# Row maxima folded into the queries instead of a second score product, with copies and slot rows moved to other engines

### What does this kernel compute?

```python
x = x + attention(layernorm(x), ctx, ctx)     # q, k, v with biases; softmax over 128 keys, scale 1/sqrt(16)
h = layernorm(x)
gate = softmax(h @ Wg + bg); top 2 of 8, renormalised
x = x + sum_e combine_w[e] * (gelu(h @ W1[e] + b1[e]) @ W2[e] + b2[e])
```

### What does the change do?

Two heads share 32 rows; a masked key copy has 16 rows that are zero, and one of these is now set to one by the key bias (`spare_row`). The mask columns of the two sides are exchanged. `negmax` is laid out so that two transposes put each maximum on the row of the side that the key copy does not use. VectorE adds the transposed maxima, scaled by `half_mask`, to the queries (`shift_queries`, two operations a batch), and the turned scores come out shifted from one product; `pick_row`, its product and ScalarE's copy of the maxima are gone. ScalarE copies the queries from PSUM with their bias, as VectorE did. GpSimd makes the slot rows `hot_s` of all groups but the last. `read_logits` and the reading of ids and ranks stand before the statistics of the second layernorm instead of behind them.

```diff
--- before.py
+++ after.py
@@ -71,8 +71,8 @@
         head_mask = sb("head_mask", [P, HC])
         pair_mask = sb("pair_mask", [P, 2])
         key_bias = sb("key_bias", [P, DC, 2])
-        is_row = sb("is_row", [P, GH])
-        pick_row = sb("pick_row", [P, GH, P])
+        half_mask = sb("half_mask", [P, 2])
+        spare_row = sb("spare_row", [P, 2])
         earlier = sb("earlier", [P, P], BF16)
         ones_bf = sb("ones_bf", [P, P], BF16)
         iota_s = sb("iota_s", [P, P], F16)
@@ -107,8 +107,8 @@
         qT = [sb(f"qT{i}", [P, DC, P]) for i in range(2)]
         km = [sb(f"km{i}", [P, DC, 2, P]) for i in range(2)]
         v_ext = [sb(f"v_ext{i}", [P, HEADS, VW]) for i in range(2)]
-        negmax = sb("negmax", [P, NG, 32])
-        negmaxT = sb("negmaxT", [P, P])
+        negmax = sb("negmax", [P, DC, NG, 32])
+        q_shift = sb("q_shift", [P, 2, DC, P])
         pT = sb("pT", [P, NG, GH, P])
         oT_sb = sb("oT_sb", [P, NG, P])
         inv_sum = sb("inv_sum", [P, HEADS])
...
@@ -387,6 +388,8 @@
             def place_ids(q):
 
                 pe.wait_ge(hot_done, q + 1)
+                if not (isinstance(q, int) and q == NU):
+                    pe.wait_ge(slots_hot, q + 1)
                 for k in range(TOPK * U):
                     m = pe.matmul(ps[:, B_R, IDS:512], hot_s[:, k, :], hot_c[:, k, :],
                                   start=(k == 0), stop=(k == TOPK * U - 1))
@@ -435,23 +438,22 @@
 
             def scores_turned(b, par):
 
+                pe.wait_ge(qs_s, b + 1)
                 for j in range(GH):
                     for i in range(NG):
                         rows32 = slice(i * 32, (i + 1) * 32)
-                        pe.matmul(ps[:, 4 + i, j * P:(j + 1) * P], km[par][rows32, j // 2, j % 2, :],
-                                  qT[par][rows32, j // 2, :], start=(j == 0), stop=False, tile_position=(i * 32, 0))
-                pe.wait_ge(nmT_sb, b + 1)
-                for j in range(GH):
-                    for i in range(NG):
-                        rows32 = slice(i * 32, (i + 1) * 32)
-                        m = pe.matmul(ps[:, 4 + i, j * P:(j + 1) * P], pick_row[rows32, j, :],
-                                      negmaxT[rows32, :], start=False, stop=(j == GH - 1), tile_position=(i * 32, 0))
+                        m = pe.matmul(ps[:, 4 + i, j * P:(j + 1) * P], km[par][rows32, j // 2, j % 2, :],
+                                      q_shift[rows32, j % 2, j // 2, :], start=True, stop=True,
+                                      tile_position=(i * 32, 0))
                         if j == GH - 1:
                             m.then_inc(st_ps, 1)
 
             def turn_max(b):
                 pe.wait_ge(max_s, b + 1)
-                pe.transpose(ps[:, B_NM, 0:P], negmax[:].rearrange("p i r -> p (i r)"), ident[:]).then_inc(nmT_ps, 1)
+                for c in range(DC):
+                    m = pe.transpose(ps[:, B_NM, c * P:(c + 1) * P], negmax[:, c].rearrange("p i r -> p (i r)"),
+                                     ident[:])
+                m.then_inc(nmT_ps, 1)
 
             def times_v(b, par):
                 pe.wait_ge(exp_s, b * NG + NG)
@@ -459,7 +461,7 @@
                 for g in range(NG):
                     for i in range(GH):
                         m = pe.matmul(ps[i * VW:(i + 1) * VW, B_PV, g * P:(g + 1) * P],
-                                      v_ext[par][:, g * GH + i, :], pT[:, g, i, :], start=True, stop=True,
+                                      v_ext[par][:, g * GH + i, :], pT[:, g, i ^ 1, :], start=True, stop=True,
                                       tile_position=(0, i * VW))
                 m.then_inc(pv_s, 1)
 
...
@@ -686,9 +687,12 @@
                                            bias=key_bias[:, c, side:side + 1], scale=pair_mask[:, side:side + 1])
                 m.then_inc(km_s, 1)
 
-            def copy_maxT(b):
-                act.wait_ge(nmT_ps, b + 1)
-                act.copy(negmaxT[:], ps[:, B_NM, 0:P]).then_inc(nmT_sb, 1)
+            def copy_q(b, par):
+                act.wait_ge(q_ps, b + 1)
+                for c in range(DC):
+                    m = act.activation(qT[par][:, c, :], ps[:, B_Q, c * P:(c + 1) * P], ACT.Identity,
+                                       bias=bias_cols[:, NE * FC + c:NE * FC + c + 1])
+                m.then_inc(q_sb, 1)
 
             def copy_x2T(b):
                 act.wait_ge(xn2T_ps, b + 1)
@@ -736,8 +740,8 @@
                     if not (start and u == 0):
                         act.wait_ge(o_ps, b)
                     act.copy(oT_sb[:], ps[:, B_PV, :].rearrange("p (g n) -> p g n", g=NG)).then_inc(o_sb, 1)
-                    if more1:
-                        copy_maxT(b + 1)
+                    if more2:
+                        copy_q(b + 2, u % 2)
                     if not (start and u == 0):
                         copy_x2T(b - 1)
                     if not (last and u >= U - 3):
...
@@ -851,11 +856,16 @@
                 dve.tensor_scalar(vare[:, first:end, :], mv[:, first:end, 1:2], 1e-5, None, ALU.add
                                   ).then_inc(stats_done, 1)
 
-            def copy_q(b, par):
-                dve.wait_ge(q_ps, b + 1)
-                dve.tensor_tensor(qT[par][:], ps[:, B_Q, 0:D].rearrange("p (c n) -> p c n", c=DC),
-                                  bias_cols[:, NE * FC:NE * FC + DC].unsqueeze(2).to_broadcast([P, DC, P]),
-                                  ALU.add).then_inc(q_sb, 1)
+            def shift_queries(b, par):
+
+                dve.wait_ge(nmT_ps, b + 1)
+                dve.wait_ge(q_sb, b + 1)
+                if not (isinstance(b, int) and b == 0):
+                    dve.wait_ge(st_ps, b * NG)
+                for side in range(2):
+                    m = dve.scalar_tensor_tensor(q_shift[:, side], ps[:, B_NM, 0:D].rearrange("p (c n) -> p c n", c=DC),
+                                                 half_mask[:, 1 - side:2 - side], qT[par][:], ALU.mult, ALU.add)
+                m.then_inc(qs_s, 1)
 
             def row_max(b):
 
@@ -863,7 +873,8 @@
                 if not (isinstance(b, int) and b == 0):
                     dve.wait_ge(nmT_ps, b)
                 for i in range(NG):
-                    m = dve.tensor_reduce(negmax[:, i, 0:GH], ps[:, i, :].rearrange("p (j n) -> p j n", j=GH),
+                    m = dve.tensor_reduce(negmax[:, :, i, 0:32:16],
+                                          ps[:, i, :].rearrange("p (c s n) -> p c s n", c=DC, s=2),
                                           AX_X, ALU.max, negate=True)
                 m.then_inc(max_s, 1)
 
@@ -878,10 +889,9 @@
                     more2 = not (last and u >= U - 2)
                     if more1:
                         row_max(b + 1)
+                        shift_queries(b + 1, (u + 1) % 2)
                     else:
                         route(q - 1, u)
-                    if more2:
-                        copy_q(b + 2, u % 2)
 
                     def from_bank():
                         if u == 0 and not start:
@@ -909,15 +919,15 @@
                     dve.wait_ge(x1_out, b * 16)
                 dve.tensor_tensor(x1[:], att[:], x_all[:, bass.ds(b, 1), :].rearrange("p o d -> p (o d)"),
                                   ALU.add).then_inc(x1_s, 1)
+                if not initial:
+                    read_logits(b - 1, (u - 1) % U)
+                meanwhile()
                 dve.wait_ge(x1_s, b + 1)
                 did(dve.bn_stats(stats2[:], x1[:]))
                 settle(own=True)
                 did(dve.bn_aggr(mv2[:], stats2[:]))
                 settle()
                 dve.tensor_scalar(vare2[:], mv2[:, 1:2], 1e-5, None, ALU.add).then_inc(var2_s, 1)
-                if not initial:
-                    read_logits(b - 1, (u - 1) % U)
-                meanwhile()
                 dve.wait_ge(rstd2_s, b + 1)
                 if not initial:
                     dve.wait_ge(xn2_out, b * 16)
@@ -1041,7 +1051,7 @@
                 settle()
 
             def route_columns():
-                did(dve.tensor_copy(slot_f[:], slot_i[:]))
+                dve.tensor_copy(slot_f[:], slot_i[:]).then_inc(slots_s, 1)
                 did(dve.scalar_tensor_tensor(col_f[:], code[:], -float(TPE), tile_i[:], ALU.mult, ALU.add))
                 settle()
 
@@ -1059,10 +1069,11 @@
                 did(dve.tensor_tensor(onehot[:, k], codes[:], bc(code[:, k, :]), ALU.is_equal))
                 settle()
 
-            def one_hots(q, k):
+            def one_hots(q, k, slots=False):
 
                 for u in range(U):
-                    dve.tensor_scalar(hot_s[:, k * U + u, :], iota_s[:], slot_f[:, k, u:u + 1], None, ALU.is_equal)
+                    if slots:
+                        dve.tensor_scalar(hot_s[:, k * U + u, :], iota_s[:], slot_f[:, k, u:u + 1], None, ALU.is_equal)
                     m = dve.tensor_scalar(hot_c[:, k * U + u, :], iota_c[:], col_f[:, k, u:u + 1],
```

(51 more changed lines are left out.)

### What did one profiled run look like?

How to read it: one execution, slowest core, us unless ns; L and a number is a source line. 1 busy time by engine, 2 the same in 40 slices (tenths; PEclk the granted TensorE clock), 3 DMA queues, 4 the chain that set the end, 5 groups by cost and what they waited for, 6 DMA issues and landing times.

```text
span 442.4 us, 12755 instructions
## 1 busy us (share of the span) xinstructions
PE 390.5 (88%) x4378; PEld 365.4 (83%) x4379; DVE 296.3 (67%) x825; ACT 233.4 (53%) x497; POOL 200.9 (45%) x258
## 2 busy tenths in 40 slices
PE   4898989989999965159899999999999999999990
PEld 3787868878888854149799999999999999999990
DVE  4576546777787776828456866866859586866550
ACT  3466764556666442017344844845757474845440
POOL 4255351111111110076644765775766766566732
PEclk9999997999999995559999999999999999999995
DMA  7961111111111011051833173282171713233221
GB/s 217 394 239 39 37 38 37 39 49 48 49 36 27 26 47 29 2 179 62 243 43 50 31 228 58 36 240 47 38 236 28 245 31 50 31 48 48 44 34 15
DMA packets 32279, 37.81 MB, mean 85 GB/s; under 512 B 7220, under 2 KB 28664, under 8 KB 32120
## 3 DMA queue, kind: packets, MB, share of 16 engines
q1 hardware_dynamic: 22592, 26.94, 18.0%
q0 software_dynamic: 9024, 10.16, 13.4%
q10 hardware_dynamic: 632, 0.31, 0.3%
HBM read 28.93 MB, written 10.55 MB: 89 GB/s over the span
## 4 chain that ended last, share of the span: by engine, by line
PE 68%; DVE 13%; issue 9%; POOL 4%; ACT 3%; DMA 2%; POOLq 1%; ACTq 0%; DVEq 0%
PE ps L598 9%; PE ps L599 9%; PE ps L603 9%; PE ps L615 7%; PE ps L616 7%; PE ps L614 7%; DVE negmax L866 4%; PE ps L583 2%; PE ps L408 2%; PE ps L441 2%; PE ps L432 2%; PE ps L414 2%; PE ps L447 2%; PE ps L423 1%; PE ps L475 1%
## 5 line engine op out<-in xcount | busy, mean ns | idle before, releaser
L778 ACT ACTIVATE h_chunk<-ps,bias_now 128x256 f32<-128x256 f32 x168 | 79.2, 475 | 96.2 <-PE ps L603 81.1
L1340 POOL DMA_INDIRECT out<-yw,put_idx x48 | 84.3, 1757 | 28.7 <-issue 19.4
L598 PE MATMUL ps<-xT_hi,w_hi 128*128 128x256 f32 x336 | 87.7, 283 | 1.3 <-ACT xT_hi L814 0.8
L599 PE MATMUL ps<-xT_hi,w_lo 128*128 128x256 f32 x336 | 87.1, 281 | 0.0
L614 PE MATMUL ps<-w_hi,hT_lo 128*128 128x256 f32 x296 | 84.2, 285 | 0.0
L615 PE MATMUL ps<-w_lo,hT_hi 128*128 128x256 f32 x296 | 82.6, 279 | 0.0
L616 PE MATMUL ps<-w_hi,hT_hi 128*128 128x256 f32 x296 | 82.5, 279 | 0.0
L603 PE MATMUL ps<-xT_lo,w_hi 128*128 128x256 f32 x336 | 67.0, 281 | 0.0
L598 PEld LDWEIGHTS ps<-xT_hi,w_hi 128*128 128x128 f32 x336 | 63.9, 190 | 2.4 <-ACT xT_hi L814 1.2
L599 PEld LDWEIGHTS ps<-xT_hi,w_lo 128*128 128x128 f32 x336 | 63.9, 190 | 0.0
L1223 DVE TENSOR_TENSOR hT_lo<-h_chunk,hT_hi 128x512 fp32r<-128x512 f32 x84 | 58.3, 694 | 2.9
(11 more groups left out here) (178 smaller groups left out, 670.2 us busy)
## 6 DMA issues: line engine op xcount, KB each, us to landing
w_raw<-in_L_ffn_W SPq DMA_DIRECT2D x16, 1024.0 KB, 7.8
ctxT<-in_ctx SPq DMA_DIRECT2D x16, 128.0 KB, 2.2
out<-x SPq DMA_DIRECT2D x16, 128.0 KB, 1.7
token_table<-xn SPq DMA_DIRECT2D x16, 128.0 KB, 1.7
x_all<-in_x SPq DMA_DIRECT2D x1, 1536.0 KB, 9.2
b_bc<-in_L_ffn_b SPq DMA_DIRECT2D x1, 1024.0 KB, 13.6
out<-yw,put_idx POOLq DMA_INDIRECT x48, 4.0
rows<-token_table,get_idx POOLq DMA_INDIRECT x44, 3.0
```

The source lines that it names most:

```text
L598: pe.matmul(hidden, w_hi[:, c, :], xT_hi[:, c, :], start=(c == 0), stop=False)
L599: pe.matmul(hidden, w_lo[:, c, :], xT_hi[:, c, :], start=False, stop=False)
L778: act.activation(h_chunk[:, f % 4, :], ps[:, f % 4, 0:ITEM], ACT.Gelu_apprx_tanh, bias=bias_now[par][:, f:f + 1]).then_inc(h_act, 1)
L1340: pool.indirect_dma_start(out_rows, bass.IndirectOffsetOnAxis(put_idx[:, half:half + 1], 0), yw[half][:], None, bounds_check=N - 1, oob_is ...
```

### How long did it take before?

| | |
|---|---|
| time before, median of 3 | 444.47 us (444.13 to 450.53) |
| the profiled execution, its own time / span of its trace | 444.12 us / 442.4 us |
| PE (TensorE) busy | 390.5 us, 88% |
| DVE (VectorE) busy | 296.3 us, 67% |
| ACT (ScalarE) busy | 233.4 us, 53% |
| POOL (GpSimd) busy | 200.9 us, 45% |
| granted TensorE clock, mean | 0.948 of full |

### What happened to the run time?

The kernel now needs 1.4% more time.

The changed kernel takes 451.97 us (median of 20; before 444.87 in the same comparison). The ratio is 1.014, 95% interval 1.0116 to 1.0163: 6.2 us slower. The ratio leaves out executions in a slower state of the chip, which the medians, 7.1 us apart, contain. The profiled execution took 452.32 us, with a span of 450.6 us.

What follows compares the result with a forecast made beforehand. VectorE was taken to pace the attention batches from 65 to 160 us more often than TensorE. TensorE-paced batches -3.5 us, VectorE-paced +2.5 and start-up +0.5 gave -0.5 us: 444 us predicted, range 438 to 450.

Steps and rivals of the forecast that it cites:

- The gap before the reciprocal: VectorE in attention: two shifts replacing the query copy add 0.1 to 0.6 us a batch, +4 us over ten VectorE-paced batches.
- Reads +3: VectorE in attention: reading logits, ids and ranks ahead of the statistics costs 0.16 to 0.4 us, +3 us over ten batches.
- slot rows -4.5: VectorE in attention: eight slot rows moved to GpSimd save about 1.5 us a routing group, -4.5 us in all.
- Six batches paced by TensorE: Attention batches where TensorE sets the pace: dropping the row-pick products gains at most 0.7 us each, about -3.5 us.
- The expert phase behind them is untouched: Behind the 16 attention batches, which end at about 180 us: the change was taken not to touch the experts; no term.

### Why was the prediction wrong?

The forecast was no change, 444 us within 438 to 450; the kernel takes 451.97 us against 444.87, 6.2 us more by the ratio of 1.014.

**The main cause is the fold of the maxima into the queries, 3.6 of the 6.2 us; the rest comes with the other two parts, VectorE's reads of logits, ids and ranks moved ahead of the statistics and the slot rows on GpSimd.** With the fold undone and the other two parts kept, the kernel takes 447.86 us, 0.59% above before; with it, 1.40%. The difference is 0.8%, uncertain by 0.4%. The two parts without the fold cost 2.6 us, and in their trace the way from the attention to the experts is 2.9 us longer than before. The parts do not simply add: with the slot rows back on VectorE, the fold and the reads cost 2.87%, 12.8 us, of which the move of those rows to GpSimd gives back some 6.5 us, 4.4 of them seen in VectorE's loop.

**How the fold costs in the attention.** Each batch goes through VectorE's loop: row maxima, their transposition, and then the division and the statistics. The fold takes 0.89 us of product off TensorE, which the loop waits for in only some batches, and puts two operations of 0.48 us into the loop. In the 14 batches from the second maxima to the last the way from transposition to reciprocal grew by 4.1 us, TensorE was late by 1.4 us less, and slot rows and reads together gave 1.0 us: the loop grew by 1.7 us. TensorE's saving became waiting, 15.9 us for the maxima instead of 8.0. Keeping TensorE's clock up with unread products in that wait did not shorten the loop (138.8 us against 138.2), so this part is VectorE's path, not the clock. Without the fold, with the other two parts, the attention ends as before (160.7 us against 160.5). The loop of the changed kernel varies more than that of the kernel before: 137.0, 138.2 and 139.6 us in three traces with the same attention, against 136.5 to 136.6. So the loop shows 0.4 to 3.0 us of the fold's 3.6; where the rest lies is not shown.

**The forecast, step by step.**
- The gap before the reciprocal was to grow by 0.1 to 0.6 us a batch, +4 us: it grew by 4.1 us, 0.3 us a batch. Right.
- Reads +3 and slot rows -4.5, together -1.5 us: -1.0 us in the trace. Right for the sum; the slot rows gave 2.9 us between reciprocal and next maxima.
- Six batches paced by TensorE were to gain 0.7 us each, -3.5 us: 1.4 us came. This term was mis-sized. Before, TensorE was late by more than 0.4 us in five batches, but only twice by more than 1 us, and in the changed kernel a lateness of 1.72 us in the second batch and 1.36 us in the fourteenth is still there.
- "The expert phase behind them is untouched" was the step that failed: what lies behind the steady attention was put at nothing. The experts' instructions are the same, their time is not. The hand-off, the last batch's way to the first expert, was not priced at all, though reads and slot rows stand in it too: it grew by 2.5 us, and by 2.9 us with the fold undone.

**What was lost behind the attention.** Three pairs of traces (changed kernel and kernel before: as they are, with TensorE's waits in the hand-off filled in both, and with a weight load held back in both) show the differences, in us:

| pair | attention | hand-off | experts |
|---|---|---|---|
| as they are | +1.5 | +2.5 | +4.2 |
| waits filled | +0.5 | +2.5 | +0.5 |
| load held | +3.3 | +2.8 | +2.5 |

The hand-off's 2.5 us is the steady part, and it comes with the reads and the slot rows, not with the fold. One trace of each kernel, in us, from the last transposition of maxima:

| kernel | to the last reciprocal | from there to the variance | from there to the first expert | hand-off |
|---|---|---|---|---|
| before | 9.1 | 2.0 | 22.9 | 33.9 |
| changed | 10.4 | 3.0 | 23.0 | 36.4 |
| changed, reads behind the statistics again | 8.4 | 2.0 | 23.9 | 34.3 |
| changed, slot rows on VectorE again | 10.4 | 2.4 | 22.7 | 35.4 |
| before, reads ahead and slot rows on GpSimd (no fold) | 11.8 | 2.1 | 22.9 | 36.8 |

The kernel before, TensorE at the start of the hand-off (start us, us):

```profile
160.49 0.33 PE L454 MATMUL ps<-ident,negmax 128*128 128x128 f32 x1 [1.68 <-DVE negmax L866]
...
161.72 0.59 PE L481 MATMUL ps<-wg_sb,xn2T 128*128 128x8 f32 x4
162.24 1.17 PE L441 MATMUL ps<-qT,km 32*128 32x128 f32 x32
163.23 1.07 PE L447 MATMUL ps<-negmaxT,pick_row 32*128 32x128 f32 x32
166.50 1.21 PE L461 MATMUL ps<-pT,v_ext 128*32 128x128 f32 x32 [2.19 <-ACT pT L713]
```

The changed kernel:

```profile
161.98 0.44 PE L454 MATMUL ps<-ident,negmax 128*128 128x128 f32 x2 [3.24 <-DVE negmax L876]
...
163.33 1.00 PE L483 MATMUL ps<-wg_sb,xn2T 128*128 128x8 f32 x4
164.26 2.09 PE L445 MATMUL ps<-q_shift,km 32*128 32x128 f32 x32
168.55 1.94 PE L463 MATMUL ps<-pT,v_ext 128*32 128x128 f32 x32 [2.19 <-ACT pT L717]
```

The kernel before with reads ahead and slot rows on GpSimd, no fold:

```profile
160.66 0.33 PE L458 MATMUL ps<-ident,negmax 128*128 128x128 f32 x1 [1.67 <-DVE negmax L870]
...
161.89 1.00 PE L485 MATMUL ps<-wg_sb,xn2T 128*128 128x8 f32 x4
...
164.69 1.93 PE L451 MATMUL ps<-negmaxT,pick_row 32*128 32x128 f32 x32
168.81 1.94 PE L465 MATMUL ps<-pT,v_ext 128*32 128x128 f32 x32 [2.19 <-ACT pT L717]
```

In the changed kernel the clock stands at 1.2 GHz from just behind the last maxima: the turned scores take 2.09 us instead of 1.17, the last exponentials end 0.6 us later for it, and the product with v takes 0.7 us more. That is the first 1.3 us. Without the fold the clock fell at the same place, after a wait of 1.67 us instead of 3.24, and both score products and the product with v ran at the lower level. In all five traces with the reads ahead and no added product in the wait for the maxima, the clock was down by 1.2 us after the start of the last transposition at the latest; in the four with the reads behind the statistics it stayed up for at least 6 us. Why it fell there no trace shows. VectorE in the changed kernel after that:

```profile
172.35 0.26 DVE L913 RECIPROCAL inv_sum<-ps 128x16 f32<-128x16 f32 x1 [1.64 <-PE ps L477]
...
173.10 0.42 DVE L920 TENSOR_TENSOR x<-att,x_all 128x256 f32<-128x256 f32 x1
174.35 0.17 DVE L939 TENSOR_TENSOR lg<-ps,bg_bc 128x8 f32<-128x8 f32 x1 [0.82 <-PE ps L483]
174.43 0.28 DVE L1087 TENSOR_TENSOR ids<-ids,ps 128x128 f32<-128x128 f32 x1
174.63 0.42 DVE L926 BATCH_NORM_STATS2 stats<-x 128x6 f32<-128x256 f32 x1
```

The reads, now ahead of the statistics, wait 0.82 us for logits that TensorE makes at the low clock behind ids that waited for GpSimd's rows; with those rows back on VectorE the wait is 0.18 us. With the reads put back alone the hand-off was 2.1 us shorter in the trace, but the kernel took 451.69 us, no measurable gain: the two times together neither show such a gain nor exclude it.

**What stays open.** The experts' share varies between +0.5 and +4.2 us. In the pair as they are, the first three items took 3.0 us more, with a stall for the third gather and the lower clock behind it from 221 to 225 us; with that stall taken away in both kernels the medians are still 8.0 us apart. Items four to the last took 0.5 to 1.2 us more in the three pairs; in the kernel before two to four items of a trace ran 0.41 us quicker than their like, in the changed kernel none, for no reason that the trace names. Nor was the fold timed alone, with both other parts undone.

### What carries over to other kernels?

Work taken off the engine with the highest busy share is worth little where another engine's loop paces the stage; ask first what the saved time turns into, here a wait of 15.9 us instead of 8.0. Price an operation moved to the pacing engine by where it stands in that engine's order (0.96 us of shifts cost 0.3 us a batch, because they partly filled a wait and the query copy left), and look for work to take off that engine: with the fold in place the slot rows on GpSimd won some 6.5 us although GpSimd needs twice as long for each. And price the last pass of a loop by itself: there the reads and slot rows, moved to suit the steady loop, stood in the way of the next stage, which in the traces came 2 to 3 us later.

### What did the runs show of the hardware?

- The granted clock fell to 1.2 GHz in the middle of a busy attention, after single TensorE waits of 1.25 to 2.5 us, and not after every such wait: after 1.75 us at 95 us it stayed up, and after the same wait in the changed kernel with the held load it fell. The Trainium skill, "TensorE: Matmul & The Clock Gate", Part 1, "What's actually happening", says that the ramp is "run-variable"; the traces agree: in the changed kernel the first expert's products ran at the lower level for 5.8 us, and for 5.0 us with the held load, which alters no instruction ahead of them.
- The lower clock cost nothing measurable in the hand-off of the kernel before: raising it there from 0.60 to 0.95 gave a ratio of 0.997 (0.993 to 1.0009).
- Identical expert items ran at two paces at the full clock: in one item a product every 113.4 ns (11.33 us an item), in others every 117.5 ns (11.74 us). The kernel before has three of the quicker kind, four with the held load, two with the filled waits, three with the reads ahead and the slot rows on GpSimd; the changed kernel has none in these three traces. Nothing in the trace says why.
